# Split expert weights kept in a DRAM buffer instead of SBUF, in a local-attention and mixture-of-experts kernel

### What is the reference?

```python
def _ffn(x, w1, b1, w2, b2):
    h = jax.nn.gelu(x @ w1.T + b1)
    return h @ w2.T + b2
...
logits = xf @ router_w.T + router_b
routing = jax.nn.softmax(logits, axis=-1)
sel_w, sel_idx = jax.lax.top_k(routing, TOP_K)
sel_w = sel_w / sel_w.sum(axis=-1, keepdims=True)
...
shared_out = _ffn(xf, shared_w1, shared_b1, shared_w2, shared_b2)
def body(acc, params):
    w1, b1, w2, b2, we = params
    return (acc + we[:, None] * _ffn(xf, w1, b1, w2, b2), None)
acc, _ = jax.lax.scan(body, acc0, (spec_w1, spec_b1, spec_w2, spec_b2, comb.T))
return (shared_out + acc).reshape(B, T, D)
```

### What does the change do?

The halves of each expert piece go into `w_parts`, two buffers of 128 x 2 x 512, and from there to a DRAM buffer `wx` of 8 MB, by a store of 512 KB for each of the 16 pieces. SyncE issues the store of piece n-2 ahead of the raw load of piece n, and the engine that splits piece n (from n = 4) waits for it as well. In the slot loop each weight load reads `wx` instead of `w_all`; number, size, destination and order of the loads stay, and so do the arithmetic and the waits of the loop. SyncE waits for all stores ahead of the loop. `w_all` and its 64 KB a partition are gone.

```diff
+    wx = nc.dram_tensor("expert_weights", (EXPERTS, 2, P, 2 * FF), fp32, kind="Internal").ap()
...
-        w_all = sb("w_all", [P, EXPERTS, 4, FF], fp32r)
+        w_parts = [sb(f"w_parts{i}", [P, 2, FF], fp32r) for i in range(2)]
...
+        w_out = [sem(f"w_out{i}") for i in range(2)]
...
             else:
-                e = n // 2 - 1
-                src, dst = (ew1_t, ew2_t)[n % 2][e], w_all[:, e, :, :]
-            return src, dst[:, 2 * (n % 2), :], dst[:, 2 * (n % 2) + 1, :]
+                return (ew1_t, ew2_t)[n % 2][n // 2 - 1], w_parts[n % 2][:, 0, :], w_parts[n % 2][:, 1, :]
+            return src, dst[:, 2 * n, :], dst[:, 2 * n + 1, :]
...
+            def keep_parts(n):
+                sp.dma_start(wx[n // 2 - 1, n % 2], w_parts[n % 2][:, :, :].rearrange("p w f -> p (w f)").bitcast(fp32))\
+                    .then_inc(w_out[n % 2], 16)
+
             for n in range(WEIGHT_PIECES):
                 wait(sp, raw_lo, n - 1)
+                if n >= 4:
+                    keep_parts(n - 2)
                 src = raw_piece(n)[0]
...
+            for n in range(WEIGHT_PIECES - 2, WEIGHT_PIECES):
+                sp.wait_ge(raw_lo, n + 1)
+                keep_parts(n)
...
-            sp.wait_ge(raw_lo, WEIGHT_PIECES)
+            for par in range(2):
+                sp.wait_ge(w_out[par], 16 * EXPERTS)
             sp.wait_ge(sh.up, FC * SH_BEFORE)
...
                     sp.dma_start(stage[1 - par][:, 2 * layer:2 * layer + 2, :].bitcast(fp32),
-                                 w_all[:, bass.ds(e, 1), 2 * layer:2 * layer + 2, :]
-                                 .rearrange("p a w f -> p (a w) f").bitcast(fp32))\
+                                 wx[bass.ds(e, 1), layer].rearrange("a p (w f) -> p (a w) f", w=2))\
                         .then_inc(ex.w_in[layer][1 - par], 16)
...
                 pool.wait_ge(raw_lo, n)
-
+                if n >= 4:
+                    pool.wait_ge(w_out[n % 2], 16 * (n // 2 - 1))
                 g.tensor_tensor(hi, raw[n % 2][:, :], one[:, :].to_broadcast([P, FF]), ALU.mult).then_inc(raw_hi, 1)
...
                 dve.wait_ge(raw_in[n % 2], 16 * (n // 2 + 1))
+                if n >= 4:
+                    dve.wait_ge(w_out[n % 2], 16 * (n // 2 - 1))
                 v.tensor_copy(hi, raw[n % 2][:, :]).then_inc(raw_hi, 1)
```

### Where does the old version spend its time?

One profiled execution on the slowest core, in us unless ns is written; L12 is line 12 of the kernel. 1 busy time (PEld: TensorE's weight loads), 2 busy tenths in 40 slices (PEclk: granted clock), 3 DMA queues, 4 the chain that ended last, 5 costly groups with the idle time before them and its releaser, 6 DMA issues.

```text
span 439.7 us, 6009 instructions
## 1 busy us (share of the span) xinstructions
PE 333.9 (76%) x1528; PEld 253.4 (58%) x1528; DVE 291.6 (66%) x690; ACT 213.7 (49%) x399; POOL 250.8 (57%) x256
## 2 busy tenths in 40 slices
PE   2459786468987977789747999999999999778300
PEld 1224473257565747667535877777877878566200
DVE  2984559866849797796764666666666766435690
ACT  1162602340162360054634677687787787637630
POOL 2752988940776274378740056657667667666261
PEclk9988799567988896897966999999999999889855
DMA  7304213100110011014976475766756766400961
GB/s 183 95 0 119 72 49 98 46 0 2 42 55 1 11 52 36 22 53 106 167 167 199 159 256 200 237 228 202 263 201 228 271 238 199 162 0 1 332 193 48
DMA packets 48055, 54.92 MB, mean 125 GB/s; under 512 B 5388, under 2 KB 38799, under 8 KB 48032
## 3 DMA queue, kind: packets, MB, share of 16 engines
q1 hardware_dynamic: 42176, 45.75, 33.8%
q0 software_dynamic: 4992, 8.48, 6.1%
q10 hardware_dynamic: 864, 0.43, 0.5%
HBM read 17.56 MB, written 14.78 MB: 74 GB/s over the span
## 4 chain that ended last, share of the span: by engine, by line
PE 47%; DVE 21%; POOL 8%; DMA 7%; issue 6%; ACT 5%; SPq 3%; DVEq 0%; POOLq 0%; ACTq 0%
POOL rows_by_expert L559 7%; DMA arena<-rows_by_expert 5%; PE bank L1193 4%; PE bank L1172 4%; PE bank L1349 4%; PE bank L1350 4%; PE bank L1351 4%; PE bank L1362 4%; PE bank L1363 4%; PE bank L1364 4%; DVE x_all L1130 3%; PE bank L1329 2%; PE bank L1161 2%; PE bank L1335 2%; PE bank L1185 2%
## 5 line engine op out<-in xcount | busy, mean ns | idle before, releaser
L578 POOL DMA_INDIRECT expert_outputs<-arena,y_row x92 | 94.7, 1029 | 72.0 <-ACT arena L749 49.3
L559 POOL DMA_INDIRECT rows_by_expert<-rows,pos x64 | 65.3, 1020 | 57.9 <-DVE pos L956 39.4
L762 ACT ACTIVATE arena<-bank,b_tile 128x512 f32<-128x512 f32 x92 | 62.0, 704 | 37.5 <-PE bank L1364 35.9
L1114 DVE TENSOR_TENSOR h_lo<-arena,h_hi 128x512 fp32r<-128x512 f32 x92 | 63.3, 694 | 22.2 <-ACT h_hi L764 15.5
L1161 PE MATMUL bank<-arena,wcomb 128*128 128x512 f32 x48 | 26.9, 697 | 12.7 <-ACT arena L676 9.3
L1112 DVE CAST h_hi<-arena 128x512 fp32r<-128x512 f32 x46 | 20.2, 438 | 19.3 <-PE bank L1364 18.7
L674 ACT ACTIVATE arena<-bank 128x512 f32<-128x512 f32 x8 | 4.5, 595 | 58.4 <-PE bank L1155 58.4
L1193 PE MATMUL bank<-attn_sb,arena 128*128 128x128 f32 x192 | 29.3, 322 | 3.5 <-DVE arena L871 3.5
L764 ACT ACTIVATE h_hi<-bank,b_tile 128x512 fp32r<-128x512 f32 x46 | 31.9, 693 | 0.0
L1193 PEld LDWEIGHTS bank<-attn_sb,arena 128*128 128x128 f32 x192 | 28.0, 234 | 5.5 <-DVE arena L871 5.5
L871 DVE TENSOR_TENSOR arena<-bank,arena 128x384 f32<-128x384 f32 x32 | 16.9, 554 | 20.0 <-PE bank L1186 19.5
(11 more groups left out here) (195 smaller groups left out, 928.4 us busy)
## 6 DMA issues: line engine op xcount, KB each, us to landing
xt_hi<-w_all SPq DMA_DIRECT2D x24, 512.0 KB
xt_lo<-w_all SPq DMA_DIRECT2D x22, 512.0 KB, 3.0
arena<-rows_by_expert SPq DMA_DIRECT2D x23, 260.0 KB
raw<-ew_t SPq DMA_DIRECT2D x16, 256.0 KB, 2.7
arena<-expert_outputs SPq DMA_DIRECT2D x6, 512.0 KB, 6.0
rows_by_expert<-arena SPq DMA_DIRECT2D x9, 260.0 KB, 7.1
x_all<-x SPq DMA_DIRECT2D x4, 512.0 KB, 5.3
out<-x_all SPq DMA_DIRECT2D x8, 256.0 KB, 2.3
```

The lines of the kernel that those rows point to most:

```text
L559: g.indirect_dma_start(xg[:, :], bass.IndirectOffsetOnAxis(ap=pos[:, c * TB + t:c * TB + t + 1], axis=0), rows[c % 2][:, t, :], None).then ...
L578: g.indirect_dma_start(yg[:, :], bass.IndirectOffsetOnAxis(ap=y_row[par][:, j:j + 1], axis=0), y_sb[par][:, j, :], None, bounds_check=last ...
L762: last = a.activation(h_sb[:, c, :], bank[c][:, :], ACT.Gelu_apprx_tanh, bias=bias)
L1114: v.tensor_tensor(h_lo[:, c, :], h_sb[:, c, :], h_hi[:, c, :].bitcast(fp32), ALU.subtract).then_inc(ph.h_lo, 1)
```

### How fast was the old version?

| what | measured |
|---|---|
| median of 3 runs | 432.01 us (429.07 to 439.65) |
| the profiled execution's span | 439.7 us |
| PE / PEld / DVE / ACT / POOL busy | 76% / 58% / 66% / 49% / 57% |
| mean granted TensorE clock | 0.875; 1.00 from 240 to 340 us |
| Pool's ten pieces after the products of batch 1 | 56.85 to 83.69 us |
| VectorE's piece 4 | 38.84 to 39.99 us |
| longest wait of VectorE after it, for the exponentials | 3.09 us, until 44.14 us |
| slot loop | about 233 to 395 us |
| two weight loads issued for the slot loop | 299.96 (layer 1) and 302.02 us (layer 0) |
| rows load issued behind them | 303.45 us, landed at 306.49 us |
| PE's transposes of those rows, then up matmuls with the layer 0 weights | from 306.61, from 307.02 us |
| DMA engines' mean busy share, 240 to 340 us | 0.65, 220 GB/s |

### What did the forecast say?

The prediction took PE, nearly full, to bound the slot loop, with early delays absorbed by slack. It summed +0.5 early and +1 to +2 late, nothing removed, taking 432.0 to 433.5 us, range 427 to 443.

### What happened to the run time?

The edit cost 2.1% of the run time.

| | median | runs | ratio to before |
|---|---|---|---|
| before | 431.38 us | 4 (429.07 to 439.65) | |
| changed | 440.65 us | 4 (438.72 to 442.04) | 1.0213 (1.016 to 1.0266) |

A forecast was written before the change was run, and what follows sets the result against it.

The forecast's parts named there:

- the loop's risk on the rows load: Slot loop: the rows' load, issued behind two weight loads, lands only as PE wants it; a slip there costs time.
- not on the weight loads: Slot loop: 512 KB weight loads land in 3.5 us from DRAM; one issued at 302.02 is first used at 307.02, so fits.
- The strongest way to slower: Slot loop: DRAM loads hold the rows' load back by 0.5 us a tile, 23 tiles, giving 444 us; slower had chance 0.20.
- 0.5 early: Before the loop: later splits on Pool are absorbed by slack, leaving 0 to 1 us at the end, summed as +0.5.
- 1 to 2 late: Slot loop: reading weights from DRAM adds +1 to +2 us, through rows landing later.
- the landing of a 512 KB load from DRAM: Slot loop: 46 weight loads, landing in 3.0 us from SBUF, were estimated at 3.5 us from DRAM by the raw loads.
- a slip of the rows: Slot loop: if the rows' load slips 0.1 us a tile, that is 2 us.
- 2.2 us of waits in 140 us: Slot loop: PE is nearly full, waiting only for rows of tokens; even a faster DRAM source could gain only these waits.
- the early stretch: Expert weight splits, mostly Pool's: stores delay pieces, some 4 us then some 13 us later in all; slack absorbs it.
- the 19 us of slack: Before the loop: Pool's second products ended at 92.24, their score matmuls began at 111.49, so 19 us could absorb delay.

### Why the prediction landed where it did, and which step was mis-sized

**The main cause.** The changed kernel took 440.65 us against 431.38 (ratio 1.0213). In the slot loop, SyncE issues each tile's load of token rows behind two 512 KB weight loads, and all three only when PE has finished a tile. With the weights read from DRAM the weight loads landed in 4.5 to 4.8 us (3.0 to 3.5 with the weights from SBUF and everything else changed), and the rows behind them in 4.1 us (3.1); PE stood still until they came. The loop grew from 166.9 to 173.5 us. With the rows loads of the changed kernel issued one tile sooner, and nothing else altered, the loop took 163.2 us and the kernel 430.44 us (ratio 0.9972, 0.9926 to 1.0018). The kernel before with the same move took 163.6 us in the loop. So with the rows early the loop is as long from DRAM as from SBUF: what the DRAM source costs in it is that it delays one load that had no room. The loop accounts for 6.6 of the 9.3 us. Everything behind it took 43.2 to 43.4 us in every trace, so the rest would lie ahead of it, where the stores are; with the weights from DRAM but no split waiting for a store the kernel took 436.46 us (ratio 1.0144, 1.0079 to 1.021), and whether the stores cost anything is not settled.

**Right: where the risk lay.** The prediction put the loop's risk on the rows load, which "lands only as PE wants it", and not on the weight loads, which had 5.0 us from issue to use. From 240 to 380 us PE never waited for weights, neither in the changed kernel, at landings of 4.5 to 4.8 us, nor with the rows early, at 4.2 to 4.4. The strongest way to slower that it named was this mechanism, at 0.5 us a tile and 444 us. Measured were 0.3 us a tile (6.6 us over 23 tiles), and 440.65 us. It gave slower a chance of 0.20.

**Wrong: the size of the slip.** The prediction forecast 433.5 us, within a range of 427 to 443, and gave 0.73 to a time within 2%. So it forecast 1.5 us more, and 9.3 us more were measured: the range holds the result because it was wide, not because the sum was right. (Its own terms, 0.5 early and 1 to 2 late, add up to 433.5 to 434.5.) The term that failed was the landing of a 512 KB load from DRAM, estimated at 3.5 us from 256 KB raw loads that landed in 2.7, and a slip of the rows, assumed at 0.1 us a tile. The loads landed in 4.5 to 4.8 us and the rows 1 us later. The page of before also had two rows for 512 KB read from DRAM, and both were above 5 us:

```profile
arena<-expert_outputs SPq DMA_DIRECT2D x6, 512.0 KB, 6.0
x_all<-x SPq DMA_DIRECT2D x4, 512.0 KB, 5.3
```

They read in runs of 1 KB and 512 bytes where the weights have 4 KB, so they are no match either, but no row of that page had 512 KB from DRAM landing in less than 5.3 us. The raw loads ran early, with nothing but each other on SyncE's queue and the DMA engines busy 0.23 to 0.25 of the time (30 to 90 us); in the loop, three transfers of SyncE's and four scatters of GpSimd's share 16 DMA engines that were busy 0.64 of the time before and 0.70 after. The Trainium skill, "DMA: Bandwidth & Descriptors", section "Latency and other measured facts", gives HBM access latency as 0.2 us on average and 2 us at high load. That agrees in kind with 1.3 to 1.5 us more for the same bytes in the loop (4.8 against 3.5 and 4.5 against 3.0); no run here measured a DRAM load of 512 KB on an idle queue, so how much is load and how much is the memory stays open. By the two rates that the Trainium skill gives in "DMA: Bandwidth & Descriptors", section "Where 436 GB/s comes from" (435 GB/s between SBUF and SBUF, about 358 from HBM) one would estimate 0.3 us more for 512 KB, and the measured difference is well over that.

**Wrong: how full PE was.** The prediction took 2.2 us of waits in 140 us for all that was to be had in the loop, by PE's waits. Moving the rows loads forward in the kernel before took 3.3 us out of the loop and raised PE's instructions in 100 us from 479 to 500, where its busy time could only rise from 97.7 to 100. From transposes to transposes a tile took 6.67 us before, 6.98 changed, and 6.44 with the rows early, from either source; by this the kernel before lost 0.23 us a tile, 4.2 us over 18 tiles, where its waits in 140 us of the loop come to 2.2 us. (The loop got only 3.3 us shorter, as its third tile was reached 10.7 us after the first rows load where it had been 10.0.) PE's matmul records overlap (they last 0.39 us and begin 0.23 us apart) and their ends are modelled, so a tile that starts late shows little idle time and a busy share near full. In the changed kernel:

```profile
321.07 0.65 PE L1342 MATMUL bank<-ident,arena 128*128 128x128 f32 x4 [0.37 <-DMA arena<-rows_by_expert]
327.86 0.65 PE L1342 MATMUL bank<-ident,arena 128*128 128x128 f32 x4
```

The first of these tiles came 7.04 us after the one ahead of it, 0.6 us more than 6.44, and shows 0.37 us of idle time; the second came after 6.79 us and shows none. And that the rows load stood on the chain of waits at some tiles before the change was the sign that it had no room: what delays it further is paid at those tiles first, and then at others: rows loads on the chain went from five to ten.

**Half right: the early stretch.** The prediction said that the splits would come later and that slack would absorb it. Pool's second products did end later, at 100.40 us instead of 92.24, by 8.2 us where 13 were forecast; and that cost little or nothing: with the stores and their waits alone the kernel took 432.11 us (ratio 1.0037, 0.9992 to 1.0083). But the 19 us of slack that the prediction gave that step, from the end of these products to the scores that read them, was that of a profiled execution that had been held up: in the kernel before with the rows early, whose code ahead of the loop is the same, it was 11.1 us (91.71 to 102.84). And not PE alone waits for Pool: a VectorE product of 128x64 lasted 6.02 us beside Pool's products in the changed kernel, and with it the row positions that PE also needs. PE stood idle for 5.1 us and began the scores at 101.00 us, 0.6 us after Pool was done: no slack was left. That start is no later than in the two kernels whose splits wait for no store, 102.84 and 103.82 us; but in the changed kernel with the rows early it was 108.28 us, and the loop began 2.8 us later than in the kernel before with the rows early. These are single executions.

### What carries over to other kernels?

Where one queue feeds a loop, look for the transfer that is issued last and needed first, and for its landing on the chain of waits: a slower transfer ahead of it is paid for there, even if the slower one has room itself. Before a cost is put on the source or the bandwidth, issue the late transfer one step sooner; here that one edit took back 10.3 us of loop time in the slower kernel and 3.3 us in the faster one. And judge a loop by its period or by its count of instructions in a window: here the idle time shown for TensorE, 2.2 us, was about half of what it had lost.

### What did the runs show of the hardware that was not expected?

**A busy share of 0.98 with 4% of room.** With the rows early PE ran 500 instructions in 100 us against 479 at a busy time of 97.7 us, at the same granted clock of 1.00.

**Issue got cheaper as landing got dearer.** SyncE's issue of a weight load took 0.34 us from DRAM and 0.50 us from SBUF. From the layer 1 load to the rows load behind it went 2.3 to 3.0 us after and 2.8 to 3.6 us before (240 to 380 us); this gave back some of the 1 us that the rows' landing lost.

**VectorE held until a GpSimd instruction ended.** In the profiled execution of before, one subtraction on VectorE with both inputs in SBUF fell into Pool's products (85.94 to 92.24 us) and took 5.66 us. In the kernel before with the rows early, whose code ahead of the loop is the same, it came before them and took 0.96 us. Before first, then that kernel:

```profile
86.99 5.66 DVE L854 TENSOR_TENSOR p_lo<-soft,p_hi 128x384 fp32r<-128x384 f32 x1 [0.59 <-ACT p_hi L615]
```

```profile
82.58 0.96 DVE L855 TENSOR_TENSOR p_lo<-soft,p_hi 128x384 fp32r<-128x384 f32 x1 [0.59 <-ACT p_hi L616]
```

The Trainium skill, "SBUF — State Buffer", section "Who interferes with whom", says that a VectorE instruction with two SBUF inputs contends with a GpSimd instruction that reads SBUF, and that the later one waits for the whole of the other; the trace agrees, 5.66 us against 0.96. It was no exception: instructions of 128x64 that take 0.22 us elsewhere took 6.02 us in the changed kernel (94.46 us, products from 94.41 to 100.40) and 5.89 us with its rows early. The subtraction stands on the chain of waits of the profiled execution of before, so it is part of why that came to its loop 9 us late, and a reason to compare the loop and not the spans. Whether it explains the spread of the runs of before (427 to 442 us) was not tried.
